# Edge softmax with scores on (graph, head) rows, forward and backward scans, and a new order of issue

### Which function is being tuned?

```python
Xq = (H @ W_lin.T).reshape(bt, n, h, dh); Xv = (H @ W_val.T).reshape(bt, n, h, dh)
e = jnp.einsum('behd,hd->beh', jax.nn.leaky_relu(Xq[:, src] + Xq[:, dst], 0.2), a)
e = e + jnp.log(A0[src, dst] + 1e-08)[None, :, None]
e_t = e.transpose(1, 0, 2)
m = jax.ops.segment_max(e_t, src, num_segments=n)
ex = jnp.exp(e_t - m[src])
attn = ex / jax.ops.segment_sum(ex, src, num_segments=n)[src]
Vt = Xv[:, dst].transpose(1, 0, 2, 3)
Y = jax.ops.segment_sum(attn[..., None] * Vt, src, num_segments=n)
return Y.transpose(1, 0, 2, 3).reshape(bt, n, d) @ W_out.T
```

### What does the change do?

- The products that give the scores take the head vectors, padded with zeros to one block of 16 columns for each graph, as the stationary side and the 256 edges as the moving side: four products a group, summed in PSUM, that leave 16 rows (graph, head) of 256 edges. Before there were eight.
- On these rows one scan forward and one backward give each edge the maximum of its source; after the exponential, again one forward and one backward give the sum. Reciprocal and multiplication are on the same rows. Two transposes bring the result to edges on partitions. The products with `last_t`, `at_src` and `src_t` for maximum and sum, and the turning of the scores, are gone.
- `EdgeTables` no longer builds `last_t` and `restart`; it builds `barred` and `kept`, the padded heads, and the logarithms along 256 columns by one product with `adj` and one with ones.
- `Edges` has 20 ticks for 28, `EdgeTables` 14 for 13. The order of all ticks is a new string, and PRODUCTS goes from (23, 3, 7, 4, 9, 5, 8, 6) to (18, 4, 8, 5, 15, 6, 7, 9), 72 in all.

```diff
 class EdgeTables
         if t == 8:
-            link(dve.memset(self.restart[:, :], 0.0))
-            link(dve.tensor_scalar(self.restart[:, 1:EDGES], self.is_last[:, 0:EDGES - 1], FAR, None, ALU.mult))
-            link(dve.tensor_tensor(self.last_of, self.at_src, self.is_last, ALU.mult))
+            link(dve.memset(self.barred[:, 0:1], 0.0))
+            link(dve.memset(self.kept[:, 0:1], 0.0))
+            link(dve.tensor_scalar(self.barred[:, 1:], self.is_last, FAR, None, ALU.mult))
+            link(dve.tensor_scalar(self.kept[:, 1:], self.is_last, -1.0, 1.0, ALU.mult, ALU.add))
...
+            pe.matmul(self.src_turned.psum[:, EDGES:2 * EDGES], chip.const("adj"), self.at_src, start=True, stop=True)\
+                .then_inc(self.src_turned.filled, 1)
+        if t == 11:
+            self.src_turned.wait_taken(pe)
+            self.adj_sums.wait_free(pe)
+            pe.matmul(self.adj_sums.psum[0:ROWS, 0:EDGES], ones[:, 0:ROWS], self.adj_at, start=True, stop=True)\
+                .then_inc(self.adj_sums.filled, 1)
...
 class Edges, pe
             for b in range(GB):
                 self.sums[b // 2].wait_taken(pe)
-                for e in range(ET):
-                    at = (b % 2) * EDGES + e * P
-                    column = (e * GB + b) * HEADS
-                    mm = pe.matmul(self.scored.psum[:, column:column + HEADS], self.leaky[b // 2][:, at:at + P],
-                                   table.heads[:, :], start=True, stop=True)
+                at = (b % 2) * EDGES
+                mm = pe.matmul(self.scored.psum[0:ROWS, 0:EDGES], table.heads[:, b * ROWS:(b + 1) * ROWS],
+                               self.leaky[b // 2][:, at:at + EDGES], start=(b == 0), stop=(b == GB - 1))
             mm.then_inc(self.scored.filled, 1)
...
+        if t == 10:
+            self.valued.wait_taken(pe)
+            for e, fill in enumerate(self.at_edge):
+                fill.wait_free(pe)
+                pe.matmul(fill.psum[:, :], tile_of(table.at_dst, e), self.values[:, :], start=True, stop=True)\
+                    .then_inc(fill.filled, 1)
+        if t == 13:
+            self.wait_step(pe, self.SHARED)
             self.turned_back.wait_free(pe)
             for e in range(ET):
-                mm = pe.transpose(self.turned_back.psum[:, e * ROWS:(e + 1) * ROWS], self.running[:, e * P:(e + 1) * P],
+                mm = pe.transpose(self.turned_back.psum[:, e * ROWS:(e + 1) * ROWS], self.rows[:, e * P:(e + 1) * P],
                                   ident[0:ROWS, 0:ROWS])
             mm.then_inc(self.turned_back.filled, 1)
-        if t == 13:
-
-            self.turned_back.wait_taken(pe)
-            self.of_node.wait_free(pe)
-            for e in range(ET):
-                mm = pe.matmul(self.of_node.psum[:, 0:ROWS], table.last_t[:, e, :], self.running_t[:, e, :],
-                               start=(e == 0), stop=(e == ET - 1))
-            mm.then_inc(self.of_node.filled, 1)
-        if t == 15:
-            self.of_node.wait_taken(pe)
-            self.to_edges(pe, self.of_edge)
...
 class Edges, dve
         if t == 8:
             self.scored.wait_filled(dve)
             dve.wait_ge(table.logged, 1)
-            for e in range(ET):
-                op = dve.tensor_scalar(self.score[:, e, :], self.scored.psum[:, e * ROWS:(e + 1) * ROWS],
-                                       table.log_adj[:, e:e + 1], None, ALU.add)
-            op.then_inc(self.scored.taken, 1)
-        if t == 10:
-
-            self.turned_scores.wait_filled(dve)
-            dve.tensor_copy(self.rows, self.turned_scores.psum[0:ROWS, 0:EDGES]).then_inc(self.turned_scores.taken, 1)
-            self.turned_scores.wait_taken(dve)
-            dve.tensor_tensor_scan(self.running, table.restart[0:ROWS, :], self.rows, FAR, ALU.add, ALU.max)\
+            dve.tensor_tensor(self.rows, self.scored.psum[0:ROWS, 0:EDGES], table.log_adj[0:ROWS, :], ALU.add)\
+                .then_inc(self.scored.taken, 1)
+            self.scored.wait_taken(dve)
+            dve.tensor_tensor_scan(self.running, barred[:, 0:EDGES], self.rows, FAR, ALU.add, ALU.max).then_inc(self.step, 1)
+        if t == 9:
+
+            self.wait_step(dve, self.RUN)
+            dve.tensor_tensor_scan(self.whole[:, ::-1], barred[:, EDGES:0:-1], self.running[:, ::-1], FAR, ALU.add, ALU.max)\
+                .then_inc(self.step, 1)
+            self.wait_step(dve, self.PEAKED)
+            dve.tensor_tensor(self.shifted, self.rows, self.whole, ALU.subtract).then_inc(self.step, 1)
+        if t == 11:
+            dve.wait_ge(self.exp_ready, self.n + 1)
+            dve.tensor_tensor_scan(self.running, kept[:, 0:EDGES], self.shifted, 0.0, ALU.mult, ALU.add).then_inc(self.step, 1)
+            self.wait_step(dve, self.SUM)
+            dve.tensor_tensor_scan(self.whole[:, ::-1], kept[:, EDGES:0:-1], self.running[:, ::-1], 0.0, ALU.mult, ALU.max)\
                 .then_inc(self.step, 1)
         if t == 12:
+            self.wait_step(dve, self.TOTAL)
+            dve.reciprocal(self.whole, self.whole).then_inc(self.step, 1)
+            self.wait_step(dve, self.INVERTED)
+            dve.tensor_tensor(self.rows, self.shifted, self.whole, ALU.mult).then_inc(self.step, 1)
...
-PRODUCTS = (23, 3, 7, 4, 9, 5, 8, 6)
...
+PRODUCTS = (18, 4, 8, 5, 15, 6, 7, 9)
```

More of the change, by code:

```diff
@@ L1166, in pe @@
             else:
[L1167 removed]
+                chip.edges.adj_sums.wait_taken(pe)
             for half in (mix.biases.high, mix.biases.low):
@@ L1605 @@
 class EdgeTables(Stage):
-    ticks = 13
+    ticks = 14
     def __init__(self, side, work):
@@ L1618, in __init__ @@
         self.at_both = chip.constants[:, AT["att_w"].start:AT["att_b"].stop]
[L1619 to L1622, removed]
+        self.src_t = table("src_t", [P, ET, P])
+        self.barred, self.kept = table("barred", [P, 1 + EDGES]), table("kept", [P, 1 + EDGES])
+        self.log_adj = table("log_adj", [P, EDGES])
+        self.heads = table("heads", [P, GB * (ROWS + HEADS)])
         self.endsf, self.key = work[5][0:1, :], work[6][0:1, EDGES:2 * EDGES]
@@ L1632, in __init__ @@
         self.key_all, self.is_last = work[4][:, 0:EDGES], work[4][:, EDGES:2 * EDGES]
-        self.last_of = work[5][:, 0:EDGES]
-        self.adj_at = work[5][:, EDGES:2 * EDGES].rearrange("p (t n) -> p t n", n=P)
-        self.dst_t = work[6][:, 0:EDGES].rearrange("p (t n) -> p t n", n=P)
+        self.adj_at = work[5][:, EDGES:2 * EDGES]
         self.loaded, self.step, self.logged = side.sem("ends_loaded"), side.sem("etab_step"), side.sem("etab_logged")
         one, other = chip.layer_one.bank, Bank(chip.nc, chip.keep, "edge_tables_bank", chip.down[0])
-        self.keys, self.sorted, self.ends_turned, self.last_turned = one.fill(), other.fill(), one.fill(), other.fill()
+        self.keys, self.sorted, self.src_turned, self.adj_sums = one.fill(), other.fill(), one.fill(), other.fill()
         self.links = 0
@@ L1658, in dve @@
                                           in1=numbers[0:1, :], op0=ALU.mult, op1=ALU.add))
-            link(dve.tensor_scalar(self.heads[:, :], chip.const("head_of"), chip.const("a"), None, ALU.mult))
+            link(dve.memset(self.heads[:, :], 0.0))
+            link(dve.tensor_scalar(self.heads[:, :].rearrange("p (b c) -> p b c", b=GB)[:, :, 0:HEADS],
+                                   chip.const("head_of").unsqueeze(1).to_broadcast([P, GB, HEADS]), chip.const("a"), None,
+                                   ALU.mult))
         if t == 2:
@@ L1696, in dve @@
[L1696 to L1703, removed]
@@ L1706 @@
-    KEYED, RANKED, COMPARED, SUMMED = 3, 13, 20, 24
+            self.src_turned.wait_filled(dve)
+            link(dve.tensor_copy(self.src_t[:, :, :], self.src_turned.psum[:, 0:EDGES].rearrange("p (t n) -> p t n", t=ET)))
+            dve.tensor_tensor(self.adj_at, self.src_turned.psum[:, EDGES:2 * EDGES], self.at_dst, ALU.mult)\
+                .then_inc(self.src_turned.taken, 1)
+            self.src_turned.wait_taken(dve)
+        if t == 12:
+            self.adj_sums.wait_filled(dve)
+            dve.tensor_scalar(self.log_adj[0:ROWS, :], self.adj_sums.psum[0:ROWS, 0:EDGES], EDGE_EPS, None, ALU.add)\
+                .then_inc(self.adj_sums.taken, 1)
@@ L1708, in act @@
+    KEYED, RANKED, COMPARED = 4, 14, 16
     def act(self, act, t):
-        if t == 12:
-            act.wait_ge(self.step, self.SUMMED)
-            act.activation(self.log_adj[:, :], self.adj_sum[:, :], ACT.Ln).then_inc(self.logged, 1)
+        if t == 13:
+            self.adj_sums.wait_taken(act)
+            act.activation(self.log_adj[0:ROWS, :], self.log_adj[0:ROWS, :], ACT.Ln).then_inc(self.logged, 1)
     def pe(self, pe, t):
@@ L1738, in pe @@
             pe.wait_ge(self.step, self.COMPARED)
-            self.ends_turned.wait_free(pe)
-            for n, source in enumerate((self.at_src, self.at_dst)):
-                for e in range(ET):
```

(100 more changed lines are left out.)

40 lines of the change are left out of this document (3 added, 37 removed).

### What did one profiled run look like?

How to read it: one execution, slowest core, us unless ns; L and a number is a source line. 1 busy time by engine, 2 the same in 40 slices (tenths; PEclk the granted TensorE clock), 3 DMA queues, 4 the chain that set the end, 5 groups by cost and what they waited for, 6 DMA issues and landing times.

```text
span 451.0 us, 8542 instructions; the slowest of 8 cores (447.3 to 451.0 us)
## 1 busy us (share of the span) xinstructions
PE 413.1 (92%) x2014; PEld 330.0 (73%) x2014; DVE 339.2 (75%) x882; ACT 313.1 (69%) x631; POOL 189.1 (42%) x171
## 2 busy tenths in 40 slices
PE   2868999999999986899799899999999999899997
PEld 1756778887888775778578577788878877578885
DVE  3787998998867757666756547888888887788764
ACT  2257887887577575787486366658867565599884
POOL 3043557455322322112425212556546667343563
PEclk9996999999999999999999989999999999899999
DMA  7950310021100391000200003335363310030501
GB/s 216 334 188 4 112 44 11 1 95 43 31 1 1 102 309 57 1 1 2 94 2 0 1 1 97 70 56 156 31 157 75 70 49 0 3 94 4 164 25 47
DMA packets 11121, 31.01 MB, mean 69 GB/s; under 512 B 1281, under 2 KB 1921, under 8 KB 9410
## 3 DMA queue, kind: packets, MB, share of 16 engines
q1 hardware_dynamic: 11074, 30.47, 24.3%
HBM read 29.81 MB, written 0.66 MB: 68 GB/s over the span
## 4 chain that ended last, share of the span: by engine, by line
PE 74%; DVE 10%; issue 5%; ACT 4%; DMA 4%; POOL 1%; DVEq 1%; ACTq 0%; SPq 0%; POOLq 0%
PE group_psum L948 9%; PE group_psum L1175 8%; PE group_psum L1177 8%; PE group_psum L1176 8%; PE group_psum L949 8%; PE group_psum L950 8%; PE group_psum L1422 2%; DMA small_high<-group_rows 1%; PE group_psum L1428 1%; DMA small_raw<-group_rows 1%; PE group_psum L735 1%; PE group_psum L2003 1%; PE group_psum L2010 1%; PE group_psum L570 1%; PE group_psum L1415 1%
## 5 line engine op out<-in xcount | busy, mean ns | idle before, releaser
L1132 POOL TENSOR_TENSOR group_hid_low<-group_work,group_hid_high 128x512 fp32r<-128x512 f32 x88 | 123.2, 1403 | 155.5 <-ACT group_hid_high L1115 155.3
L1115 ACT ACTIVATE group_hid_high<-group_work 128x512 fp32r<-128x512 f32 x176 | 107.2, 626 | 23.4 <-DVE group_work L1102 17.4
L1065 ACT ACTIVATE group_psum<-group_psum,constants 128x512 f32<-128x512 f32 x80 | 52.2, 655 | 30.4 <-PE group_psum L950 29.9
L948 PE MATMUL group_psum<-tokens_high,big_high 128*128 128x512 f32 x128 | 53.8, 421 | 2.9 <-DVE group_work L1099 2.0
L1175 PE MATMUL group_psum<-group_hid_high,big_high 128*128 128x512 f32 x128 | 52.0, 406 | 0.0
L949 PE MATMUL group_psum<-tokens_low,big_high 128*128 128x512 f32 x128 | 50.9, 398 | 0.0
L950 PE MATMUL group_psum<-tokens_high,big_low 128*128 128x512 f32 x128 | 50.9, 398 | 0.0
L1177 PE MATMUL group_psum<-group_hid_high,big_low 128*128 128x512 f32 x128 | 50.7, 396 | 0.0
L1176 PE MATMUL group_psum<-group_hid_low,big_high 128*128 128x512 f32 x128 | 50.5, 394 | 0.0
L1130 DVE SCALAR_TENSOR_TENSOR group_hid_low<-group_work,group_hid_high 128x512 fp32r<-128x512 f32 x56 | 46.1, 827 | 1.3 <-ACT group_hid_high L1115 1.3
L549 POOL TENSOR_TENSOR group_rstd<-group_var_eps,norm_minus_half 128x4 f32<-128x4 f32 x16 | 17.0, 1063 | 57.4 <-DVE group_minus_mean L526 57.4
(11 more groups left out here) (291 smaller groups left out, 957.9 us busy)
## 6 DMA issues: line engine op xcount, KB each, us to landing
big_raw<-in_experts SPq DMA_DIRECT2D x8, 1024.0 KB, 12.8
small_raw<-group_rows SPq DMA_DIRECT2D x27, 256.0 KB, 5.2
small_high<-group_rows SPq DMA_DIRECT2D x27, 256.0 KB, 4.3
mid_raw<-in_lstm SPq DMA_DIRECT2D x2, 1024.0 KB, 22.2
mid_raw<-in_experts SPq DMA_DIRECT2D x2, 1024.0 KB, 7.1
small_raw<-in_experts SPq DMA_DIRECT2D x1, 1024.0 KB, 4.9
constants<-in_constants SPq DMA_DIRECT2D x1, 972.5 KB, 8.2
x_all<-in_x SPq DMA_DIRECT2D x2, 256.0 KB, 5.8
```

The lines of the kernel that those rows point to most:

```text
L948: pe.matmul(bank, w.high[:, mix.first(k)], high_x, start=True, stop=False)
L1065: act.activation(mix.raw_hidden(k), mix.product(k), mix.layer.act, bias=mix.bias(k)).then_inc(mix.hid_ready, 1)
L1115: act.activation(mix.halves(k)[0], mix.hidden(k), ACT.Relu if mix.rectified[k] else ACT.Copy).then_inc(mix.high_ready, 1)
L1132: return engine.tensor_tensor(low, mix.hidden(k), high.bitcast(F32), ALU.subtract)
```

### What were the times without the change?

| what | value |
|---|---|
| median of 3 runs | 452.09 us |
| the profiled execution's own time | 452.57 us |
| span in its trace, slowest core (3) | 451.0 us |
| TensorE busy with products (PE) | 413.1 us, 92% |
| VectorE (DVE) | 339.2 us, 75% |
| ScalarE (ACT) | 313.1 us, 69% |
| GpSimd (POOL) | 189.1 us, 42% |
| share of the chain that ended last | PE 74%, DVE 10%, issue 5%, ACT 4%, DMA 4% |
| granted TensorE clock, mean by core | 0.977 to 0.992 |

### What was expected?

TensorE was taken to set the end in the two edge stages, about 236 to 300 us. 8.4 - 3.9 - 2.4 + 1.5 = 3.6 us less, about 2.6 us of it counted, gave 449.5 us, range 445.5 to 454.0.

### What happened to the run time?

The edit cost 2.1% of the run time.

| | before | after |
|---|---|---|
| median, six runs of each | 452.37 us | 463.51 us |
| lowest | 451.59 us | 461.44 us |
| ratio, 95% interval | | 1.0212 (1.0162 to 1.0263) |
| the profiled execution: its own time, span | 452.57, 451.0 us | 463.33, 461.8 us |
| spans of the eight cores | 447.3 to 451.0 us | 456.7 to 461.8 us |

The kernel became slower by about 9.6 us (0.0212 of 452.37), and all eight cores show it. One run of after at 486.46 us, with a low clock on one die, is left out of the ratio.

A forecast was written before the change was run, and what follows sets the result against it.

The forecast's parts named there:

- the round trips between TensorE and VectorE: Edge stages: the other group's mixture fills the gaps between small products, so trips to VectorE cost little; no separate size.
- the added chain: Edge stages, VectorE: three more scans a group at 0.68 us, 4.1 us in all, forming one serial chain.
- slack: VectorE's spare time in the second stretch of the edge stages, put at only 5.4 us.
- The TensorE saving: Edge stages, both groups: removed products 8.4 us, added score products 3.9 us.
- more warming products: TensorE: seven more at 0.34 us each, adding at most 2.4 us, less where they stand in idle time.
- The start: Tables at the start: the 1.5 us product of line 1688 goes, with TensorE waiting behind it.
- The strongest way to the other side: Edge stages: chain delays mixture's VectorE work, TensorE idles about 4.1 us; about 456 us; slower by over 0.5%, chance 0.21.
- Its 2 us for the new order: Every stage: the new order of all ticks shifts waits and loses another 2 us, within the 456 us case.

### Why was the prediction wrong?

The prediction was 449.5 us with a range of 445.5 to 454.0 us, from less TensorE work; measured were 463.51 us, a ratio of 1.0212 (1.0162 to 1.0263).

**The main cause.** The softmax on 16 rows of 256 columns made each edge stage's serial chain on VectorE longer, and TensorE, which issues in one fixed order, waits for that chain or for mixture operations queued behind it. The stages' VectorE work went from 12.4 to 21.3 us. With the four scans, the subtraction, the reciprocal and the multiplication cut to 32 of 256 columns, all else as in the changed kernel, the ratio fell from 1.0212 to 1.0075, 6.2 of the 9.6 us; with the reciprocal alone replaced by a copy it fell to 1.0144, 3.1 us. The other way round, the kernel before with one unused reciprocal of 1.74 us added to each group's chain took 459.44 us, a ratio of 1.0144 (1.0107 to 1.0180), 6.5 us more.

**The step that failed.** The prediction said that the round trips between TensorE and VectorE cost little, since the mixture fills the gaps, and put the added chain at 4.1 us of VectorE that would be hidden in slack. Three things were wrong in it:

- *Its size.* It counted three more scans a group at 0.68 us and let the other row operations "about replace" the small ones. The reciprocal went from 354 ns on 128 x 32 to 1742 ns on 16 x 256: fewer elements in all, but eight times the columns. That is 2.8 us in both groups. The backward scan for the sum took 1.57 us and the forward one for the maximum 1.02 us in the mean, not 0.68: the backward one in both groups and the forward one in one group started while a GpSimd operation ran, 2.5 us more. In all 8.9 us were added, not 4.1.
- *What slack means.* In the kernel before VectorE had 5.4 us of slack from 270 to 300 us and more from 240 to 270 us, but that is an average over 30 us. The row operations wait for each other, one block of them ran from 245.6 to 250.7 us, and TensorE had work for only part of it: it stood 3.08 us. When, with all operations kept, mixture work was issued between the parts of that block, TensorE stood 4.3 us in all at the transposes behind it, and the ratio stayed at 1.0198.
- *The clock.* The sum had no term for it. In or after such waits the granted clock fell to 1.2 GHz for 3.4 us or more, on all eight cores; the kernel before had such a fall near 260 us on four of them, with no wait over 0.9 us ahead of it on the slowest core. From 224 us to the end of group 0's third mixture, idle time of TensorE went from 4.7 to 10.3 us and the loss to the clock from 0.9 to 3.4 us (half the time at the low level), together 8.1 us.

**The TensorE saving.** It was put at 4.5 us for the softmax's products (8.4 out, 3.9 in) and less 2.4 us for more warming products. The busy time of the stages' products did fall by 4.8 us (27.3 to 22.5). But the work that TensorE had from 224 to 370 us, with idle and clock taken off, fell by 1.7 and 2.5 us in the two kernels with the new softmax in the order of before (row operations on 256 and on 32 columns), and by 0.8 us in the changed one, which has six warming products more there. These differences are good to about 1 us. Where no clock has to be taken off it looks the same: in the order of before with 32 columns the one core that stayed at 2.4 GHz had 132.2 us of work, four such cores of the kernel before 134.0 to 134.7 us, and seven of the changed kernel with the reciprocal replaced by a copy 134.2 to 134.5 us. So about 2 us of the 4.5 showed in the order of before, and at most 1 us of the 2.1 that the warming products leave showed in the new one. Part of the rest is the price: small products overlap, and busy time divided by count gave them 0.13 us each, where four of them moved the chain that ended last by 0.35 us (kernel before, core 3):

```profile
246.28 0.35 PE group_psum L1895 x4
```

**The start.** The first attention ended 1.3 us earlier, close to the 1.5 us that were forecast for the tables, but not by the tables alone: with the same tables in the order of before it ended 0.2 and 0.8 us earlier in two kernels that do not differ up to there. By 158 us the 1.3 us were down to 0.2 us and at 224 us they were gone; where they went was not looked into.

**The strongest way to the other side.** The prediction named the right one, the delayed mixture work behind the serial chain, at 456 us and with a chance of 0.21. It had the mechanism and half of its size (4.1 us against 8.1 us of idle time and clock). Its 2 us for the new order was not far off: the stages outside 224 to 370 us lost 1.6 us in the changed kernel and 2.5 us in the one with the row operations cut down, against 0.3 us for the new softmax in the order of before. But the order was no main cause: that last kernel took 464.25 us, ratio 1.0245 (1.0226 to 1.0264).

**What stays open.** How much of the 6.2 us is due to GpSimd working beside the scans was not tried; that needs other engines for the mixture's low halves. The loss outside the edge stages was located, not taken apart. And the width is not the whole account in the order of before: there the same cut to 32 columns took the new softmax from 464.25 to 458.74 us (ratio 1.0140), 4.8 of 11.1 us. What was left from 224 to 370 us, 6.6 us, is 5.0 us more idle time and 4.0 us more lost to the clock than in the kernel before, against 2.5 us less work. One wait in it, 2.03 us, was for a mixture multiplication behind two scans that ran beside GpSimd; the others may be hand-offs or the places of the stage's steps in an order made for the old stage, which no run separates.

### What carries over to other kernels?

Count an operation that moves from 128 x 32 to 16 x 256 by its columns, and look for the slow ones among them, such as a reciprocal, before calling a chain of row operations hidden: here 2.8 us came from the reciprocal alone. Where a bound engine issues in a fixed order, the slack of another engine is not an average: ask how long the bound engine can go on without the next result, and price what is beyond with the clock that the wait costs after it. A softmax with fewer products but a longer serial chain lost here, and with the chain cut back to its old length (12.8 us of VectorE for 12.4) it was still 0.75% slower. A small product is worth what it moves on the chain of waits, not its busy time.

### What did the runs show of the hardware?

- *Reciprocal.* 341 ns on 16 x 32 and 1741 ns on 16 x 256, so 6.25 ns a column (1400 over 224), where a scan goes from 213 to 679 ns, 2.08 ns a column. A copy of 16 x 256 took 282 ns. The Trainium skill, "VectorE: DVE Perf Modes", section "First, the fixed hardware budget", says that a reciprocal is an iterative divide with a repeat count of 8; the trace agrees in so far as each column costs three times that of a scan.
- *VectorE beside GpSimd.* The scan of 0.68 us took 1.36 to 1.60 us where it started while a GpSimd subtraction on SBUF ran, and one of 32 columns took 1.32 us for 0.21, ending 0.08 us behind the GpSimd operation. Where the scan had started first, it took 0.67 to 0.68 us with up to 0.5 us of overlap. The reciprocal, with one input, took 1741 ns with no GpSimd operation beside it, with 0.63 us and with 0.86 us of overlap. The Trainium skill, "SBUF — State Buffer", section "SBUF: two separate sides", has VectorE operations with two SBUF inputs and reading GpSimd operations take turns on one port pair, which the one that starts first holds while the other is fully blocked; the trace agrees for the scans.
- *The clock.* In one execution of the kernel with the new softmax on 32 columns in the order of before, core 7 stayed at full clock from 28 to 450 us and had a span of 451.3 us, the other seven, with a half clock at some place between 225 and 300 us, 454.8 to 457.5 us. TensorE on core 7 idled 10.3 us from 224 to 370 us, the others 8.2 to 11.1 us, and the stretch took 142.5 us there and 145.3 to 148.3 us on the others. So the same program with as much idle time kept the clock on one core, and what the half clock cost the others is by these lengths 3.9 us in the mean, 4.6 us with the difference in idle time taken off, for 10.2 to 13.7 us spent at it.
